# A unit table's operations moved within a VectorE step: two groups around the first row maximum, one behind the seventh

## The chip, the cores and the metric

The kernel runs on one core of one Trainium2 chip. Five engines of a core work side by side, each from its own instruction stream and synchronised by semaphores: TensorE (PE: matmuls, with its weight loads as PEld), VectorE (DVE), ScalarE (ACT), GpSimd (POOL) and SyncE (SP, which here issues most DMAs). The metric is the device time of one execution in microseconds, as the median of several runs.

## The reference, cut to what matters

32 images of 224 x 224 pass through one transformer block:

- Patches: each image is cut into 1024 patches of 7 x 7, and each is projected to 64 features, with a bias and a position added. This gives `h`.
- Attention with one head: `q`, `k`, `v` are projections of `h`; the scores `q k^T / 8` of an image (1024 x 1024) go through a softmax along the keys, with rows masked out where the first feature of `q` or `k` is zero; the weighted sum of `v` is projected once more, added to `h`, and normalised over the 64 features.
- A mixture of 8 experts: `logits = x gate_w + gate_b`, softmax, and each of the 32,768 tokens goes to its best expert. A token's position is a running count of the tokens of that expert in front of it, over all images; past the capacity (5120) a token is dropped. An expert is `relu(x w1 + b1) w2 + b2` with 256 hidden features. The result is multiplied by the token's probability, cleaned of NaN and infinities, added to `x`, and normalised again.

```python
logits = x @ gate_w + gate_b
probs = jax.nn.softmax(logits, axis=-1)
idx = jnp.argmax(probs, axis=-1)
pos = (jnp.cumsum(one_hot, axis=0) * one_hot).sum(-1).astype(jnp.int32) - 1
kept = pos < C
hmid = jax.nn.relu(jnp.einsum('ecd,edf->ecf', buf, w1) + b1[:, None, :])
ybuf = jnp.einsum('ecf,efd->ecd', hmid, w2) + b2[:, None, :]
```

## The kernel before, in words

The work runs in steps. Step `b` treats several images at different stages at once: `max_turn`, `scores`, the exponentials and part of the weighted sum of image `b`; the row maxima of image `b + 1`; the products for `q` and `k` of image `b + 2`; the end of attention, the normalisation and the gate of image `b - 1`; the counting and the scatter of image `b - 2`. Each engine has a function `step` that issues its instructions for one step in an order written out by hand; there is no planner. Inside a step the loop runs over the eight row tiles `j` (or `k`) of an image, 128 rows each.

A step on TensorE opens with `max_turn` (L545, which turns the eight row maxima of VectorE), `positions` (L659 to L666, which reads the one-hot choice `oh` and its sum `ohs` of VectorE) and `qk_product` (L502). Then, for each row tile: `scores` (L553, L556), parts of `weighted_sum` (L569) and `max_scores` (L539). `max_scores` writes the scores of one row tile of the next image into `p_sm`, and the next `max_scores` waits for VectorE's `row_max` (L966), which reads all of it. `turn_sums` (L584) stands at `k == 1`; VectorE's `attend` waits for it, from `rs` (L988) to `tt` (L993). At `k == 2` stand `rows_turn` (L600), which waits for `tt`, and `turn_back` (L609), for which VectorE's `weigh` (`b_p`, L1130) waits.

The experts work inside the same steps, on chunks of four units of 256 tokens. A token row is scattered by GpSimd (L1307) to a region of its expert in `slots`; a chunk is loaded back with its experts' weights by SyncE's `load_chunk`. Which units a chunk takes stands in the table `tab`, which VectorE works out from the counts: for `TABLES` = 2, 4, ..., 30 this happens in step `b = TABLES + 2`, so in each even step from 4 to 32. I call these table steps, and the others plain steps. The table of image 31 comes last, at the end of step 33, and is not touched here.

A table has four groups, twelve operations in all, each of them followed by a wait for itself (`table(...)`), but for the one that writes `tab`: `full_units` (`t_f` L1057, `t_av` L1058, `t_cum` L1061, `t_c` L1063), `past_experts` (`t_ge` L1068, `t_da` L1071), `name_units` (`t_rd` L1078, `t_r` L1080, `tab` L1081) and `take_units` (`t_m` L1101, `t_x` L1102, `c_next` L1103). SyncE's `load_chunk` waits for `tab` before it reads a chunk's units from it.

VectorE's step begins with `shift` (L972), `probability`, `slot_index` (which ends with the counts that the table reads) and `qk_low` (`lo`, L959). Then follows the loop over `j`: at each `j` comes a row maximum; `split_low` (`xl`, L951, which waits for ScalarE's `xh`, L748) and `sum_of_squares` (`b_vs`, L1175) stand behind the one of `j == 0`, `attend` in front of the one of `j == 1`, `weigh` in front of `j == 2`, `scaled` behind `j == 2`, `sum_squares` (`vs`, L999) and `finite` behind `j == 3`, `to_numbers` behind 4, `gate_logits` (`lb` L1010) and `residual_sum` behind 5, `gate_gaps` (`ld`, L1017) and `centre` behind 6, `gate_choice` (the one-hot) behind 7.

GpSimd's step scatters (L1307), adds the residual (`uc`, L1280, which waits for `tt`), scatters on, makes `ve` (L1290, waits for `vs`) and `rstd` (L1291), writes finished rows out (L1319) and makes `rows` (L1297).

Of the kernel before, what the change touches and what calls it, by code (L numbers as in the profile page):

```python
# [71 lines left out]
TABLES = sorted(set(IMAGE))  # L72
# [11 lines left out]
def build(nc, x, posT, wqk, wide, deep, w, out):  # L84
    slots = nc.dram_tensor("slots", (SLOTS, ROW), F32, kind="Internal").ap()
    with ExitStack() as ctx:
# [801 lines left out]
        def _(dve):  # L888
# [73 lines left out]
            def row_max(n, p, j):  # L962
                dve.wait_ge(sm_done, NT * n + j + 1)
                if j == 0:
                    after(dve, mt_done, n - 1)
                dve.tensor_reduce(mx[:, p, j:j + 1], flat(max_place(n, j)), AX.X, ALU.max).then_inc(max_done, 1)  # L966
# [217 lines left out]
            def step(b, c, third, has):  # L1184
                par = c % 2
                q = 1 - par
                m, back, done = [chunk_of(b - i) if b <= NB else None for i in range(3)]
                inside = m is not None or back is not None
                if has(0):
                    shift(b, par)  # L1190
                if has(-2):
                    probability(b - 2, par)
                    slot_index(b - 2, par)
                if has(2):
                    qk_low(b + 2, par, c % 3, third(0))
                for j in range(NT):
                    if j == 1 and inside and has(-1):
                        attend(b - 1, q)
                    if back is not None and j == 2:
                        weigh(back)  # L1200
                    if has(1):
                        row_max(b + 1, q, j)
                    if j == 1 and not inside and has(-1):
                        attend(b - 1, q)
                    if b - 2 in TABLES[:-1]:
                        if j == 1:
                            full_units(b - 2)
                        if j == 2:
                            past_experts(b - 2)
                        if j == 3:  # L1210
                            name_units(b - 2)
                        if j == 4:
                            take_units(b - 2)
                    if j == (0 if has(0) else 3) and has(3):
                        split_low(b + 3)
                    if has(-1):
                        if j == 3:
                            sum_squares(b - 1)
                        if j == 5:
                            gate_logits(b - 1)  # L1220
                        if j == 6:
                            gate_gaps(b - 1)
                        if j == 7:
                            gate_choice(b - 1)
                    if done is not None:
                        if j == 0:
                            sum_of_squares(done)
                        if j == 2:
                            scaled(done)
                    if back is not None:  # L1230
                        if j == 3:
                            finite(back)
                        if j == 4:
                            to_numbers(back)
                        if j == 5:
                            residual_sum(back)
                        if j == 6:
                            centre(back)

                if b - 2 == TABLES[-1]:  # L1240
                    full_units(b - 2)
                    past_experts(b - 2)
                    name_last(b - 2)
# [176 lines left out]
```

## Time and profile before

| | |
|---|---|
| median of 3 runs | 1161.47 us (1160.88 to 1163.07) |
| the profiled execution | 1161.18 us, its span 1159.4 us |
| granted TensorE clock, mean | 0.946 |
| TensorE (PE) busy | 1032.9 us, 89% of the span |
| VectorE (DVE) busy | 897.3 us, 77% |
| ScalarE (ACT) busy | 726.6 us, 63% |
| GpSimd (POOL) busy | 694.8 us, 60% |
| row maxima (L966, `mx<-p_sm`) | 252 of 1219 ns, 307.1 us busy, 82.0 us of idle time in front |

Busy time is the time in which an engine had an instruction in work; matmuls are pipelined and their ends are modelled, so a busy TensorE may still have waited a little. The page's chain follows the work that ended last back from the end of the execution; its shares say where time spent less would show. In a timeline each row is one instruction or a merged run of them (`x4` is four); a bracket at its end names idle time of the engine in front of it, and what ended it.

### The profile page before, as it was taken

The numbers are of one execution on the slowest core, as the hardware profiler recorded it, in microseconds if no ns is written. First come the engines' busy times: TensorE is split into PE (matmuls) and PEld (weight loads), VectorE is DVE, ScalarE is ACT, GpSimd is POOL, SyncE is SP. The second block draws the span as 40 slices with busy tenths as digits, with TensorE's granted clock in tenths as the row PEclk, the third lists the DMA queues.
The fourth block names the chain that finished last, engine by engine and source line by source line (L and its number), as shares of the span: only waits on it lengthen the run. The fifth ranks groups of instructions, "written<-read, shape, count | busy, mean of one in ns | idle before, by whom it ended". The sixth has DMA issues, their size and how long they took to land.

```text
span 1159.4 us, 18858 instructions
## 1 busy us (share of the span) xinstructions
PE 1032.9 (89%) x5534; PEld 583.4 (50%) x5534; DVE 897.3 (77%) x1843; ACT 726.6 (63%) x1141; POOL 694.8 (60%) x694
## 2 busy tenths in 40 slices
PE   4899999999999999999999999999999999755650
PEld 3455555555555555555555555555555554433320
DVE  5567787789898988888898989898888887554452
ACT  2355455667777777776777777777777667534540
POOL 0014445447776676766766767766676767775665
PEclk9999999999999999999999999999999999756765
DMA  5324335444444443535344444444353513034300
GB/s 127 96 69 108 95 89 141 109 103 111 120 122 109 111 125 95 152 86 151 94 124 117 112 108 113 124 122 110 95 138 81 151 37 92 20 100 125 92 18 9
DMA packets 76732, 118.93 MB, mean 103 GB/s; under 512 B 16652, under 2 KB 52959, under 8 KB 76630
## 3 DMA queue, kind: packets, MB, share of 16 engines
q1 hardware_dynamic: 59798, 100.61, 34.9%
q0 software_dynamic: 16832, 17.11, 4.8%
q8 instruction: 45, 0.74, 0.3%
q14 instruction: 57, 0.47, 0.1%
HBM read 49.64 MB, written 18.11 MB: 58 GB/s over the span
## 4 chain that ended last, share of the span: by engine, by line
PE 56%; DVE 24%; issue 10%; ACT 4%; another core or an unknown queue 2%; POOL 2%; DMA 1%; SPq 1%; POOLq 0%; DVEq 0%; ACTq 0%
PE p_u L569 15%; PE p_st L553 9%; DVE mx L966 8%; PE p_st L556 7%; PE p_sm L539 5%; PE p_misc L502 4%; PE p_misc L525 4%; PE p_misc L632 3%; PE p_misc L648 2%; PE p_misc L584 2%; ACT xh L748 1%; POOL out L1319 1%; DVE ld L1017 1%; ACT b_h L806 1%
## 5 line engine op out<-in xcount | busy, mean ns | idle before, releaser
L1307 POOL DMA_INDIRECT slots<-rows,idx x256 | 260.8, 1019 | 218.4 <-issue 149.4
L966 DVE TENSOR_REDUCE mx<-p_sm 128x1 f32<-128x1024 f32 x252 | 307.1, 1219 | 82.0 <-PE p_sm L539 74.8
L765 ACT ACTIVATE pT<-p_st 128x1024 f32<-128x1024 f32 x256 | 262.0, 1023 | 168.5 <-PE p_st L556 124.4
L1319 POOL DMA_INDIRECT out<-b_o,b_ix x270 | 285.4, 1057 | 112.7 <-issue 72.7
L569 PE MATMUL p_u<-pT,vv 128*64 128x512 f32 x1024 | 262.7, 612 | 0.0
L553 PE MATMUL p_st<-mQ,sK 128*128 128x512 f32 x512 | 184.9, 442 | 4.9 <-ACT pT L765 3.0
L556 PE MATMUL p_st<-mR,sR 72*128 72x512 f32 x512 | 162.3, 398 | 0.0
L539 PE MATMUL p_sm<-sK,mQ 64*128 64x512 f32 x252 | 130.9, 520 | 6.0 <-DVE mx L966 3.4
L553 PEld LDWEIGHTS p_st<-mQ,sK 128*128 128x128 f32 x512 | 79.9, 190 | 103.5 <-issue 79.6
L539 PE MATMUL p_sm<-hi,mQ 64*128 64x512 f32 x252 | 130.7, 519 | 0.0
L556 PEld LDWEIGHTS p_st<-mR,sR 72*128 72x128 f32 x512 | 97.7, 191 | 23.1
L569 PEld LDWEIGHTS p_u<-pT,vv 128*64 128x64 f32 x1024 | 56.5, 135 | 96.1 <-issue 85.2
L806 ACT ACTIVATE b_h<-p_misc,b_w 128x256 f32<-128x256 f32 x244 | 95.5, 475 | 8.0 <-PE p_misc L632 3.5
L1280 POOL TENSOR_TENSOR uc<-tt,hh 128x576 f32<-128x576 f32 x32 | 42.1, 1317 | 81.5 <-DVE tt L993 80.1
L539 PEld LDWEIGHTS p_sm<-sK,mQ 64*128 64x128 f32 x252 | 46.9, 186 | 86.8 <-issue 66.8
L743 ACT ACTIVATE hi<-p_misc 128x1024 fp32r<-128x1024 f32 x32 | 32.8, 1024 | 80.5 <-PE p_misc L502 52.2
L632 PE MATMUL p_misc<-b_xT,b_w 64*128 64x256 f32 x488 | 74.9, 428 | 6.3 <-issue 2.9
L525 PE MATMUL p_misc<-w_px,xt 114*128 114x137 f32 x504 | 76.6, 296 | 0.0
L525 PEld LDWEIGHTS p_misc<-w_px,xt 114*128 114x128 f32 x504 | 63.7, 192 | 15.5 <-issue 15.5
L584 PEld LDWEIGHTS p_misc<-w_j,uu 128*128 128x128 f32 x512 | 62.0, 192 | 5.0 <-ACT uu L770 2.5
L632 PEld LDWEIGHTS p_misc<-b_xT,b_w 64*128 64x128 f32 x488 | 45.3, 199 | 34.1 <-issue 24.4
L584 PE MATMUL p_misc<-w_j,uu 128*128 128x73 f32 x512 | 61.1, 272 | 1.2 <-ACT uu L770 1.2
(189 smaller groups left out, 1557.8 us busy)
## 6 DMA issues: line engine op xcount, KB each, us to landing
b_w<-in_w SPq DMA_DIRECT2D x136, 193.5 KB
mQ<-hi SPq DMA_DIRECT2D x64, 256.0 KB
b_in<-slots SPq DMA_DIRECT2D x136, 66.0 KB
sK<-hi SPq DMA_DIRECT2D x32, 256.0 KB
sK<-lo SPq DMA_DIRECT2D x32, 256.0 KB
mR<-lo SPq DMA_DIRECT2D x32, 256.0 KB
sR<-hi SPq DMA_DIRECT2D x32, 256.0 KB
xt<-in_x SPq DMA_DIRECT2D x32, 196.0 KB
```

Source lines behind the costliest of these rows:

```text
L525: last = pe.matmul(projected(n, r)[:, j // 2, (j % 2) * GP:(j % 2 + 1) * GP], xt[0:KTOK, p, t * P:(t + 1) * P], w_px[:, :], start=True, st ...
L539: last = pe.matmul(max_place(n, j)[:, a, :], mQ[t][h, j * P:(j + 1) * P], keys[h, a * HALF:(a + 1) * HALF], start=True, stop=True)
L553: pe.matmul(p_st[:, a, :], sK[t][:, k * P:(k + 1) * P], mQ[t][:, a * HALF:(a + 1) * HALF], start=True, stop=False)
L556: last = pe.matmul(p_st[:, a, :], sR[p][0:D + NT, k * P:(k + 1) * P], mR[p][0:D + NT, a * HALF:(a + 1) * HALF], start=False, stop=True)
L569: last = pe.matmul(p_u[c:c + D, a, :], vv[:, p, k, :], pT[k % 4][:, a * HALF:(a + 1) * HALF], start=(r == 0), stop=(r == 3))
L584: last = pe.matmul(p_misc[:, j // 4, (j % 4) * GT:(j % 4 + 1) * GT], uu[:, j * P:(j + 1) * P], w_j[:, :], start=True, stop=True)
L632: pe.matmul(place[:, u, v * UNIT:(v + 1) * UNIT], b_w[h, r, v, u, f * P:(f + 1) * P], b_xT[h, v, :], start=True, stop=True).then_inc(b_h_d ...
L765: act.activation(pT[k % 4][:, :], flat(p_st), ACT.Exp).then_inc(exp_done, 1)
L806: act.activation(b_h[:, f, u, v, :], place[:, u, v * UNIT:(v + 1) * UNIT], ACT.Relu, bias=b_w[:, r, v, u, W1C + HB * D + f:W1C + HB * D + ...
L966: dve.tensor_reduce(mx[:, p, j:j + 1], flat(max_place(n, j)), AX.X, ALU.max).then_inc(max_done, 1)
L1307: pool.indirect_dma_start(slots, bass.IndirectOffsetOnAxis(ap=idx[:, p, j:j + 1], axis=0), rows[:, p, j, :], None, bounds_check=SLOTS - 1, ...
L1319: pool.indirect_dma_start(out_rows, bass.IndirectOffsetOnAxis(ap=b_ix[:, o, j:j + 1], axis=0), b_o[:, o, j, :], None, bounds_check=T - 1, ...
```

## The change

Inside VectorE's loop over `j`, in table steps, three of the four groups are issued elsewhere. `full_units` moves from behind row maximum 1 to in front of row maximum 0; `past_experts` from behind row maximum 2 to right behind row maximum 0 (in front of `split_low`, `sum_of_squares` and `attend`); `take_units` from behind row maximum 4 to behind row maximum 6. `name_units` stays behind row maximum 3. No instruction is added, removed or altered.

```diff
@@ in VectorE's step, loop over j
                     if back is not None and j == 2:
                         weigh(back)
+                    if j == 0 and b - 2 in TABLES[:-1]:
+                        full_units(b - 2)
                     if has(1):
                         row_max(b + 1, q, j)
+                    if j == 0 and b - 2 in TABLES[:-1]:
+                        past_experts(b - 2)
                     if j == 1 and not inside and has(-1):
                         attend(b - 1, q)
                     if b - 2 in TABLES[:-1]:
-                        if j == 1:
-                            full_units(b - 2)
-                        if j == 2:
-                            past_experts(b - 2)
                         if j == 3:
                             name_units(b - 2)
-                        if j == 4:
+                        if j == 6:
                             take_units(b - 2)
                     if j == (0 if has(0) else 3) and has(3):
                         split_low(b + 3)
```

## Rows read from the trace of the kernel before

**Rows 1.** The page's chain that ended last, share of the span by engine.

```profile
PE 56%; DVE 24%; issue 10%; ACT 4%; another core or an unknown queue 2%; POOL 2%; DMA 1%; SPq 1%; POOLq 0%; DVEq 0%; ACTq 0%
```

**Rows 2.** The chain in order of time, step 8: start us, us, what.

```profile
262.31 0.69 DVE b_vs L1175
...
285.68 1.48 PE p_misc L502 x6
```

**Rows 3.** TensorE's timeline, table step 16: start us, us, instruction, idle before.

```profile
503.10 0.71 PE L502 MATMUL p_misc<-xh,w_qkh 114*128 114x512 f32 x2
...
507.47 0.50 PE L539 MATMUL p_sm<-sK,mQ 64*128 64x512 f32 x1
...
513.34 0.66 PE L600 MATMUL p_misc<-c_wide,b_x 128*128 128x128 f32 x4
...
517.08 0.50 PE L539 MATMUL p_sm<-sK,mQ 64*128 64x512 f32 x1
...
533.85 0.20 PE L661 MATMUL p_sm<-acc,ones 128*128 128x64 bf16 x1 [0.16 <-issue]
...
534.12 0.70 PE L502 MATMUL p_misc<-xh,w_qkh 114*128 114x512 f32 x2
```

**Rows 4.** TensorE's timeline, L502 at both ends of plain step 23.

```profile
721.17 0.71 PE L502 MATMUL p_misc<-xh,w_qkh 114*128 114x512 f32 x2
...
751.41 0.71 PE L502 MATMUL p_misc<-xh,w_qkh 114*128 114x512 f32 x2
```

**Rows 5.** VectorE's timeline, table step 16.

```profile
506.52 1.22 DVE L959 TENSOR_TENSOR lo<-p_misc,hi 128x1024 fp32r<-128x1024 f32 x1
...
508.01 1.22 DVE L966 TENSOR_REDUCE mx<-p_sm 128x1 f32<-128x1024 f32 x1 [0.27 <-PE p_sm L539]
...
509.72 1.22 DVE L951 TENSOR_TENSOR xl<-xr,xh 50x1024 fp32r<-50x1024 f32 x1 [0.48 <-ACT xh L748]
...
512.24 0.76 DVE L993 TENSOR_TENSOR tt<-p_misc,rm 128x576 f32<-128x576 f32 x1
...
512.92 1.22 DVE L966 TENSOR_REDUCE mx<-p_sm 128x1 f32<-128x1024 f32 x1
...
514.05 0.40 DVE L1057 TENSOR_SCALAR t_f<-t_cnt 128x8 uint32<-128x8 uint32 x1
...
515.20 0.69 DVE L1130 TENSOR_TENSOR b_p<-p_misc,b_in 128x512 f32<-128x512 f32 x1
...
516.94 0.22 DVE L1068 TENSOR_TENSOR t_ge<-c_wide,t_c 128x64 f32<-128x64 f32 x1
...
517.39 0.20 DVE L1179 RECIPROCAL b_rs<-b_sd 128x8 f32<-128x8 f32 x1
...
518.24 1.22 DVE L966 TENSOR_REDUCE mx<-p_sm 128x1 f32<-128x1024 f32 x1
...
526.21 0.22 DVE L1010 TENSOR_TENSOR lb<-lg,c_wide 128x64 f32<-128x64 f32 x1
...
529.26 1.52 DVE L1017 TENSOR_TENSOR ld<-lb,lm 128x64 f32<-128x64 f32 x1
```

**Rows 6.** VectorE's timeline, table step 32.

```profile
1003.56 0.16 DVE L1057 TENSOR_SCALAR t_f<-t_cnt 128x8 uint32<-128x8 uint32 x1
```

**Rows 7.** VectorE's timeline, plain step 17.

```profile
544.55 0.76 DVE L993 TENSOR_TENSOR tt<-p_misc,rm 128x576 f32<-128x576 f32 x1
```

**Rows 8.** TensorE's timeline, plain step 17.

```profile
545.46 0.63 PE L600 MATMUL p_misc<-c_wide,b_x 128*128 128x128 f32 x4 [1.02 <-DVE tt L993]
```

**Rows 9.** GpSimd's timeline, table step 16.

```profile
520.79 0.30 POOL L1290 TENSOR_SCALAR ve<-vs 128x8 f32<-128x8 f32 x1 [1.38 <-DVE vs L999]
...
526.05 0.97 POOL L1319 DMA_INDIRECT out<-b_o,b_ix  x1 [0.30 <-issue]
...
529.62 1.07 POOL L1297 TENSOR_TENSOR rows<-uc,rstd 128x512 f32<-128x512 f32 x1
```

**Rows 10.** Waits, whole span: who waited for whom, us, times, longest us.

```profile
DVE rs L988 <- remote: 6.2, 5, 1.4
```

## The prediction

> **What bounds the kernel now.** I read the page's chain first: TensorE holds 56% of it and VectorE 24% [rows 1], so both are on the path and the question is where each one is. The chain in order of time answers that: in a table step (an even step, in which VectorE also works out a part of the unit table) it enters VectorE at `b_vs`, just behind `xl`, and leaves it only at the step's end, for the first matmul of the next step [rows 2]. So in a table step whatever VectorE does between `tt` and the step's end is paid for.
>
> Then I set TensorE's timeline of a table step beside that of a plain one, from the first `qk_product` matmul (L502) to the next. Table step 16 takes 534.12 - 503.10 = 31.02 us [rows 3], plain step 23 takes 751.41 - 721.17 = 30.24 [rows 4]. Up to L600 the two run alike (513.34 - 503.10 = 10.24 us in step 16); the 0.78 us are lost behind it, as waits for row maxima that come late and, at the end, for the one-hot (L661 with its idle 0.16 [rows 3]). This 0.78 us is all that a faster VectorE can give back in one table step.
>
> VectorE's timeline of step 16 shows the room: it sits idle 0.27 us ahead of row maximum 0 (TensorE has not delivered the scores) and 0.48 us ahead of `xl` (ScalarE's `xh` is late) [rows 5]. Behind `xl` no row of the step names an idle time again. The table's work stands behind the idle places.
>
> **The change, part by part.** No instruction is added or removed: the same twelve small operations of a table are issued in another order, in 15 steps (4, 6, ..., 32). No DMA is moved; the DMA queue's loads wait for `tab`, which stays behind row maximum 3. Eleven steps (8 to 28) have the full pattern; I work out step 16.
>
> *`full_units` (four chained operations, each with its wait) goes ahead of row maximum 0.* Today it takes 515.20 - 514.05 = 1.15 us, of which `t_f` takes 0.40 [rows 5]. In step 32 `t_f` takes 0.16 [rows 6], so the group alone costs 1.15 - 0.24 = 0.91 us. What stretches `t_f` today stands right behind `tt`, where GpSimd's `uc` runs; `uc` waits for `tt` and so can't be at the new place. I take 0.91 there; 1.15 is the upper end.
> A short operation follows one of 1.22 us after 514.05 - 512.92 = 1.13 us [rows 5], so `t_f` starts at 506.52 + 1.13 = 507.65, the group ends at 508.56, and row maximum 0 starts there and not at 508.01: 0.55 us later. I cost that at nothing: TensorE needs this maximum only for row 1's scores, and L553, L556 and L584 stand ahead of those in its order. Without that cover it would cost up to 0.55.
>
> *`past_experts` (two operations) goes behind row maximum 0, ahead of `xl`.* It costs 517.39 - 516.94 = 0.45 us [rows 5]. Row maximum 0 lets it start at 508.56 + 1.13 = 509.69, so `xl` starts at 510.14 instead of 509.72: 0.42 us later. Of the 1.36 us put ahead of `xl`, 0.94 fall into the two idle times (0.75) and the overlap behind two long instructions. Queued behind are `b_vs` (ScalarE's `b_sd` waits for it, but spends its time on a table load just then) and `attend`, that is `tt`, for which TensorE's L600 and GpSimd's `uc` wait. `tt` ends at 512.24 + 0.76 + 0.42 = 513.42 [rows 5].
>
> *The price at L600.* In plain step 17 `tt` ends at 544.55 + 0.76 = 545.31 and L600, having waited, starts at 545.46: 0.15 us from one to the other [rows 7, 8]. So L600 starts at 513.42 + 0.15 = 513.57 instead of 513.34: 0.23 us of TensorE's time lost. Today L600 follows `tt` after 0.34, so `tt` can be 0.19 later for nothing. If nothing of the two groups were hidden, `tt` would be 1.36 us late and the loss 1.17; if all were hidden, 0.
>
> *What comes free behind it.* VectorE has 1.15 + 0.45 = 1.60 us less to do between `tt` and row maximum 3, so it comes to wait for TensorE there, as in a plain step. The row maximum follows L539 by 508.01 - 507.47 = 0.54 us [rows 3, 5] when it has to wait. L539 of row 3 stands at 517.08 and includes a wait; at a plain pace behind the later L600 it would come near 517.2, so row maximum 3 starts at 517.74 instead of 518.24: 0.50 us earlier. `vs`, and with it GpSimd's `ve` and, 8.83 us behind that, its `rows` [rows 9], come as much earlier.
>
> *`take_units` goes from behind row maximum 4 to behind row maximum 6*, still ahead of `ld`. `ld` takes 1.52 us today because it ends only with GpSimd's `rows` (529.62 + 1.07 = 530.69 against 529.26 + 1.52 = 530.78) [rows 5, 9]. `ld` then meets a `rows` that is 0.50 us earlier, and ends with it, at 530.28. From there to the one-hot nothing waits for anything else, so L661 comes at 533.35 instead of 533.85 and L502 at 533.62 instead of 534.12.
> By TensorE alone: 513.57 + 30.24 - 10.24 = 533.57. The two differ by 0.05, so a table step becomes 0.50 us shorter, which is 0.78 lost today, less 0.23 at L600, less 0.05.
>
> The Trainium skill speaks against the new place: "SBUF — State Buffer", section "SBUF: two separate sides", says that VectorE and GpSimd share one port pair under an exclusive lock, that a VectorE instruction with two inputs in SBUF falls under it against a GpSimd one that reads SBUF, and that the loser waits out the whole other instruction. The `ld` row bears the waiting out, though not that the first to start wins: `ld` starts 0.36 us ahead of `rows`. By the rule the table's operations, which have two such inputs, could wait out GpSimd's scatters at the new place; that is the first rival below.
>
> *The sum.* 11 steps x 0.50 = 5.5 us. The four other table steps I put at nothing together: step 6 has no such waits and loses about 0.2, steps 4 and 30 gain some tenths, and in step 32 VectorE idles anyway. The profiled execution takes 1161.18 us (span 1159.4); 1161.18 - 5.5 = 1155.7, and the median of the runs lies 0.29 above the profiled execution: 1156.0. The bounds per step: from +0.78 (nothing lost at L600) to 0.78 - 1.17 = -0.39 (nothing hidden), that is 8.6 us faster to 4.3 slower.
>
> **The rivals.**
> *Slower: the table's operations wait out a scatter.* The place is `full_units` and `past_experts` beside GpSimd's scatter DMAs; one of its DMA instructions takes 0.97 us [rows 9]. If one operation per table waits for a scatter, 0.8 us on average, `tt` ends 0.42 + 0.8 = 1.22 us late, L600 loses 1.22 - 0.19 = 1.03, and the step becomes 1.03 + 0.05 - 0.78 = 0.30 us longer: 11 x 0.30 = 3.3 us, 1161.5 + 3.3 = 1164.8. It decides where `tt` is later by more than 0.73 + 0.19 = 0.92 us. For it: `ld` and `t_f` wait for tensor instructions of GpSimd [rows 5, 9]. Against it: `lb`, with two inputs in SBUF, runs at 526.21 beside GpSimd's DMA of 526.05 and takes 0.22 us [rows 5, 9].
>
> *No change: the late semaphore.* In five steps `rs` waits for something that the profile calls remote, 6.2 us in all [rows 10]; in plain step 17 it makes `tt` late and L600 stands 1.02 us [rows 8]. What brings it the profile doesn't show, and the new order may meet it more often: five more at 1.02 eat 5.1 of the 5.5 us: 1161.1. Against it: on TensorE nothing ahead of L584, whose sums `rs` reads, is moved.
>
> *More than forecast.* The same five stalls vanish because plain steps now begin without a wait for the one-hot: 1156.0 - 5.1 = 1150.9. Only the coincidence speaks for it.
>
> **How the numbers follow.** Forecast 0.64, at 1156.0; its own range, with 0.3 to 0.75 us per step, is 1153 to 1158. Table operations held: 0.13. More late semaphores: 0.15. Fewer: 0.08. A measurement of this kernel tells about 0.2% (2.3 us) from no change, so faster means below 1159.15 and slower above 1163.8. Faster: 0.64 + 0.08, and 0.02 from mild cases of the second rival: 0.74. Slower: 0.11 of the first rival's 0.13. Same: the rest, 0.15. The range from 1150.9 to 1161.5 leaves out most of the first rival and the tails.
>
> **What would show it.** Right: in the table steps `t_f` takes 0.16 to 0.2 us and stands ahead of row maximum 0; the idle times of 0.27 and 0.48 us are gone; `tt` starts about 0.4 us later against L502 and L600 shows a wait of about 0.2; row maxima 3 to 5 show waits for L539; L502 to L502 falls from 31.02 to about 30.5; plain steps keep 30.24. Wrong: L600 waits over 0.7 us, table operations of over 0.5 us ahead of `xl`, L661 still idle for the one-hot, or more than five `rs` rows with a remote wait.

## The result, and the profile after

The changed kernel takes 1177.67 us in the median of 10 runs (1171.74 to 1184.35), the kernel before beside it 1161.17 (10 runs, 1159.34 to 1165.32): a ratio of 1.0139, with a 95% interval from 1.0111 to 1.0167. I had forecast 1156.0 with a range up to 1161.5. The profiled execution of after took 1170.61 us (span 1168.8), less than any of the ten.

**What was meant to happen in a table step did happen, up to one wait.** TensorE's and VectorE's timelines of step 16 after, to be read against [rows 3] and [rows 5]:

```profile
505.66 0.71 PE L502 MATMUL p_misc<-xh,w_qkh 114*128 114x512 f32 x2
...
516.14 0.63 PE L600 MATMUL p_misc<-c_wide,b_x 128*128 128x128 f32 x4 [0.18 <-DVE tt L993]
...
529.50 1.20 PE L525 MATMUL p_misc<-w_px,xt 114*128 114x137 f32 x8
...
532.40 1.95 PE L648 MATMUL p_misc<-b_h,b_w 128*64 128x256 f32 x16 [0.78 <-issue]
...
536.59 0.27 PE L545 MATMUL p_sm<-c_wide,mx 128*8 128x128 f32 x1
536.70 0.20 PE L661 MATMUL p_sm<-acc,ones 128*128 128x64 bf16 x1
...
536.98 0.71 PE L502 MATMUL p_misc<-xh,w_qkh 114*128 114x512 f32 x2
```

```profile
510.21 0.16 DVE L1057 TENSOR_SCALAR t_f<-t_cnt 128x8 uint32<-128x8 uint32 x1
...
511.12 1.23 DVE L966 TENSOR_REDUCE mx<-p_sm 128x1 f32<-128x1024 f32 x1
...
512.72 1.22 DVE L951 TENSOR_TENSOR xl<-xr,xh 50x1024 fp32r<-50x1024 f32 x1
...
515.24 0.76 DVE L993 TENSOR_TENSOR tt<-p_misc,rm 128x576 f32<-128x576 f32 x1
...
520.28 1.22 DVE L966 TENSOR_REDUCE mx<-p_sm 128x1 f32<-128x1024 f32 x1 [0.38 <-issue]
```

`t_f` takes 0.16 us, the idle times of 0.27 and 0.48 are gone, L600 waits 0.18, row maximum 3 now waits 0.38 for TensorE, and L661 has no idle time. But the step still takes 536.98 - 505.66 = 31.32 us, because `down` (L648) waits 0.78 us, where before it had no wait in this step. Without that wait it would be 30.54, the forecast.

**What was not meant to happen** is in the waits of the whole span (who waited for whom, us in total, times, longest), the first row beside [rows 10]:

```profile
DVE rs L988 <- remote: 14.2, 11, 1.4
...
PE p_misc L648 <- issue: 9.7, 12, 1.3
```

and in the plain step 17 behind it, here of TensorE, VectorE and GpSimd in turn; L600 answers to [rows 8]:

```profile
542.81 1.90 PE L584 MATMUL p_misc<-w_j,uu 128*128 128x73 f32 x16
...
548.48 0.63 PE L600 MATMUL p_misc<-c_wide,b_x 128*128 128x128 f32 x4 [1.19 <-DVE tt L993]
```

```profile
546.89 0.21 DVE L988 RECIPROCAL rs<-p_misc 128x8 f32<-128x8 f32 x1 [1.31 <-remote]
```

```profile
541.05 0.97 POOL L1307 DMA_INDIRECT slots<-rows,idx  x1 [3.33 <-issue]
...
544.88 0.97 POOL L1307 DMA_INDIRECT slots<-rows,idx  x1 [0.30 <-issue]
```

L584 ends at 542.81 + 1.90 = 544.71. `rs` reads only L584's sums and VectorE is idle, yet it starts at 546.89, 2.18 us behind. I call this a late report: the matmuls are recorded as done, and the engine that waits for them learns of it much later. TensorE itself isn't held there: in before, its instructions between L584 and L600 start at the same distances from L502 in the late step 17 as in step 23, which is not late, to within 0.01 us. The late report now happens in all ten plain steps from 9 to 27 (and in step 26), where before it happened in four of them (9, 11, 17 and 25, and in step 26). L600, which waits for `tt` behind it, stands 11.6 us in the ten plain steps, where it stood 4.3.

L648's wait has the same root one engine further. `down` waits for ScalarE's `vv` (L757), and that for the L525 group:

```profile
531.62 0.38 ACT L757 ACTIVATE vv<-p_misc 128x252 f32<-128x252 f32 x1 [1.41 <-PE p_misc L525]
```

L525 ends at 529.50 + 1.20 = 530.70, `vv` starts 0.92 us behind; in step 16 of before it started 0.12 behind 526.90 + 1.20 = 528.10 (TensorE and ScalarE):

```profile
526.90 1.20 PE L525 MATMUL p_misc<-w_px,xt 114*128 114x137 f32 x8
```

```profile
528.22 0.38 ACT L757 ACTIVATE vv<-p_misc 128x252 f32<-128x252 f32 x1 [0.62 <-PE p_misc L525]
```

I add up each trace from L502 to L502, by kind of step. That leaves out what lies ahead of step 4 (142.6 us before, 139.2 after), steps 5 and 7, and what lies behind step 28 (251.2 and 252.7). Executions differ there by themselves: a second trace of the kernel before (`before_again`, below) has 139.5 and 257.0 us.

| us | 11 table steps 8 to 28 | 10 plain steps 9 to 27 | steps 4 and 6 |
|---|---|---|---|
| before | 342.9 | 310.9 | 55.9 |
| after | 346.7 | 316.7 | 57.6 |

The table steps carry 8.9 us of waits at L648 that were not there before. In three plain steps of before (15, 19 and 21) `down` did wait, 2.3 us in all, for the same reason: `vv` starts 0.89 to 0.93 us behind L525's end. After, these three waits are gone.

### The profile page after: what moved, and what is told of

Same layout as the page of the kernel before. It is cut to its first block, busy times and chain, and to the rows that moved or that the text cites. A ratio compares the mean times of both kernels' runs of the same rounds, so it can differ in the third digit from the quotient of the medians.

```text
span 1168.8 us, 18841 instructions
## 1 busy us (share of the span) xinstructions
PE 1025.6 (88%) x5534; PEld 581.4 (50%) x5534; DVE 903.1 (77%) x1843; ACT 729.7 (62%) x1141; POOL 696.0 (60%) x694
## 4 chain that ended last, share of the span: by engine, by line
PE 65%; DVE 14%; issue 11%; ACT 3%; another core or an unknown queue 3%; POOL 2%; DMA 1%; SPq 0%; POOLq 0%; DVEq 0%; ACTq 0%
PE p_u L569 16%; PE p_st L553 10%; PE p_st L556 8%; PE p_sm L539 7%; PE p_misc L525 6%; PE p_misc L632 4%; PE p_misc L648 4%; PE p_misc L502 3%; DVE mx L966 3%; PE p_misc L584 2%; PE p_misc L600 1%; DVE tt L993 1%; POOL out L1319 1%; ACT b_h L806 1%
## 5 line engine op out<-in xcount | busy, mean ns | idle before, releaser
L1307 POOL DMA_INDIRECT slots<-rows,idx x256 | 257.9, 1007 | 226.5 <-issue 156.7
L1319 POOL DMA_INDIRECT out<-b_o,b_ix x270 | 287.2, 1064 | 109.9 <-issue 70.0
L553 PE MATMUL p_st<-mQ,sK 128*128 128x512 f32 x512 | 183.5, 440 | 6.3 <-ACT pT L765 3.3
L539 PE MATMUL p_sm<-sK,mQ 64*128 64x512 f32 x252 | 130.6, 518 | 6.5 <-DVE mx L966 4.7
L553 PEld LDWEIGHTS p_st<-mQ,sK 128*128 128x128 f32 x512 | 79.4, 189 | 104.8 <-issue 84.2
L539 PE MATMUL p_sm<-hi,mQ 64*128 64x512 f32 x252 | 130.3, 517 | 0.0
L539 PEld LDWEIGHTS p_sm<-sK,mQ 64*128 64x128 f32 x252 | 46.7, 185 | 86.3 <-issue 64.4
L632 PE MATMUL p_misc<-b_xT,b_w 64*128 64x256 f32 x488 | 72.7, 418 | 5.3 <-issue 2.0
L525 PE MATMUL p_misc<-w_px,xt 114*128 114x137 f32 x504 | 76.6, 296 | 0.0
L525 PEld LDWEIGHTS p_misc<-w_px,xt 114*128 114x128 f32 x504 | 63.7, 192 | 15.6 <-issue 15.6
L584 PEld LDWEIGHTS p_misc<-w_j,uu 128*128 128x128 f32 x512 | 62.0, 192 | 5.0 <-ACT uu L770 2.5
L648 PE MATMUL p_misc<-b_h,b_w 128*64 128x256 f32 x432 | 54.2, 394 | 11.4 <-issue 9.7
L584 PE MATMUL p_misc<-w_j,uu 128*128 128x73 f32 x512 | 61.1, 272 | 1.1 <-ACT uu L770 1.1
```

Of the source, the lines that this page charges most:

```text
L525: last = pe.matmul(projected(n, r)[:, j // 2, (j % 2) * GP:(j % 2 + 1) * GP], xt[0:KTOK, p, t * P:(t + 1) * P], w_px[:, :], start=True, st ...
L539: last = pe.matmul(max_place(n, j)[:, a, :], mQ[t][h, j * P:(j + 1) * P], keys[h, a * HALF:(a + 1) * HALF], start=True, stop=True)
L553: pe.matmul(p_st[:, a, :], sK[t][:, k * P:(k + 1) * P], mQ[t][:, a * HALF:(a + 1) * HALF], start=True, stop=False)
L584: last = pe.matmul(p_misc[:, j // 4, (j % 4) * GT:(j % 4 + 1) * GT], uu[:, j * P:(j + 1) * P], w_j[:, :], start=True, stop=True)
L632: pe.matmul(place[:, u, v * UNIT:(v + 1) * UNIT], b_w[h, r, v, u, f * P:(f + 1) * P], b_xT[h, v, :], start=True, stop=True).then_inc(b_h_d ...
L1307: pool.indirect_dma_start(slots, bass.IndirectOffsetOnAxis(ap=idx[:, p, j:j + 1], axis=0), rows[:, p, j, :], None, bounds_check=SLOTS - 1, ...
```

## Why the reports come late: where GpSimd's scatters fall

GpSimd's timeline gave the lead. In every plain step L584 ends 7.7 us behind L502. In step 17 after, the fourth slot scatter begins at 544.88, 0.17 us behind that end. Before, in steps 17 and 23 (late and not late), it began here:

```profile
541.80 1.01 POOL L1307 DMA_INDIRECT slots<-rows,idx  x1 [0.30 <-issue]
...
728.85 1.02 POOL L1307 DMA_INDIRECT slots<-rows,idx  x1 [0.30 <-issue]
```

with L584's end at 541.86 and 728.90 (TensorE's rows):

```profile
539.96 1.90 PE L584 MATMUL p_misc<-w_j,uu 128*128 128x73 f32 x16
...
727.00 1.90 PE L584 MATMUL p_misc<-w_j,uu 128*128 128x73 f32 x16
```

So before, the scatter began 0.05 to 0.08 us ahead of the end in nine of the ten plain steps, and three of the nine had the late report; in the tenth, step 25, it began 0.08 behind, and the report was late. After, it begins 0.07 to 0.18 behind the end, and the report is late each time.

What moved it is the very wait that the change was to remove. VectorE's step opens with `shift` (L972), which waits for `max_turn` (L545). Before, TensorE ran L545 at 533.42 and then stood for the one-hot until L661 at 533.85 [rows 3], so `shift` had a start of 0.30 us on L502 (TensorE and VectorE before):

```profile
533.42 0.27 PE L545 MATMUL p_sm<-c_wide,mx 128*8 128x128 f32 x1 [0.17 <-DVE mx L966]
```

```profile
533.82 1.22 DVE L972 TENSOR_TENSOR mR<-p_sm,c_neg 8x1024 fp32r<-8x1024 f32 x1
```

After, L661 follows L545 by 0.11 us, and `shift` starts only 0.08 ahead of L502:

```profile
536.90 1.22 DVE L972 TENSOR_TENSOR mR<-p_sm,c_neg 8x1024 fp32r<-8x1024 f32 x1 [0.25 <-issue]
```

`slot_index` and GpSimd's scatters follow from there: the first scatter comes 541.05 - 536.98 = 4.07 us behind L502, where it came at 3.85. Nothing ahead of L584 is moved on TensorE, but everything is moved against it.

At L525 it is the fifth output scatter (L1319) in step 16 after:

```profile
530.88 0.97 POOL L1319 DMA_INDIRECT out<-b_o,b_ix  x1 [0.30 <-issue]
```

It begins 0.18 us behind the end of L525; before, 0.54 behind, with no late report:

```profile
528.64 0.97 POOL L1319 DMA_INDIRECT out<-b_o,b_ix  x1 [0.30 <-issue]
```

**Theory:** a GpSimd scatter that begins within some tenths of a microsecond of the end of a matmul group makes that group's report late, and the change pushes two scatters there. **Rivals:** the table's operations themselves or the place of `take_units`; the sum of the transfers, wherever the scatters lie; the bytes of `load_chunk`. Two other things that begin at the end of L584 are not it by themselves: in the plain steps of before, late or not, ScalarE's table load (L831) begins 0.07 to 0.09 us ahead of that end and SyncE's load of `xr` 0.12 to 0.14 behind it.

As a condition, the theory is too simple in both directions. In steps 15, 19 and 21 of before no scatter begins within 0.9 us of the end of L525 (one that began some 1 us ahead is just over), and the report is late all the same; and scatters at the same small distance did no harm in other steps, as the third set shows. What the experiments test is whether the place of the scatters decides about the waits.

## The experiments

Each time is a median, with the ratio to the kernel before in the same rounds. Each set ran on a chip of its own. The kernel before took 1170.2 and 1170.0 us beside the first and third set, and 1162.8 and 1161.1 beside the second and fourth.

### First set: which part of the change, and the phase alone

**`e_front`**: the first two groups moved, `take_units` left where it was.

```diff
-                        if j == 6:
+                        if j == 4:
                             take_units(b - 2)
```

> The two groups ahead of and behind row max 0 moved, the last group left behind row max 4. Theory of the phase (TensorE's report of `turn_done`, L584, comes late by 1.2 us whenever GpSimd's fourth slot scatter of the step begins 7.8 us or later behind L502, and the front move brings every plain step there): the loss stays, 1171 to 1180 us, with a remote wait of 1.2 us or more at `rs` L988 in 9 or 10 of the plain steps 9 to 27, and L648's waits of 0.7 us in the table steps stay. Rival of the last group (its first operation now lies beside GpSimd's `rows`, and what follows is late): the loss goes with it, 1155 to 1162 us, at most five remote waits at `rs`.

Measured: 1187.74 us, 1.0157 (1.0120 to 1.0193). Eight of the ten plain steps, and step 22, have the remote wait at `rs` (12.2 us), a further one waits 0.64 us, and L648 waits 1.45 to 1.67 us in every table step, not 0.7. The time lies above the theory's range, which went by a kernel before of 1161 us. The loss stays without the last group's move, and the larger wait goes with a scatter in another place: an output scatter begins here 0.29 us ahead of L525's end (537.98 + 1.20 = 539.18), and `vv` starts 1.80 behind it. Rows of step 16 from TensorE, GpSimd and ScalarE:

```profile
537.98 1.20 PE L525 MATMUL p_misc<-w_px,xt 114*128 114x137 f32 x8
...
541.76 1.95 PE L648 MATMUL p_misc<-b_h,b_w 128*64 128x256 f32 x16 [1.47 <-issue]
```

```profile
538.89 0.97 POOL L1319 DMA_INDIRECT out<-b_o,b_ix  x1 [0.30 <-issue]
```

```profile
540.98 0.38 ACT L757 ACTIVATE vv<-p_misc 128x252 f32<-128x252 f32 x1 [1.94 <-remote]
```

**`e_take`**: only `take_units` moved.

```diff
-                        if j == 4:
+                        if j == 6:
                             take_units(b - 2)
```

> Only the last group moved, from behind row max 4 to behind row max 6; the first two stay where they were. Theory of the phase: VectorE's first half of the table step is as before, TensorE enters the plain steps as before, so 1159 to 1164 us and four to six remote waits at `rs`. Rival of the last group: 1168 to 1180 us, with most plain steps late.

Measured: 1175.55 us, 1.0046 (1.0024 to 1.0067). Six late plain steps, no wait of over 0.23 us at L648 in the table steps, but each of these (but for step 22, which has a late `rs`) is about 0.4 us longer than before: `t_x` now meets GpSimd's `rows` and takes 1.71 us, and the rest of the group's time comes on top. So neither expectation holds in full: the time is the rival's, the count of late steps the theory's. The last group alone is a small loss of its own, and does not bring the late reports of all plain steps.

**`before_held`**: the kernel before, and on GpSimd one memset ahead of the four slot scatters in the plain steps.

```diff
+                if held:
+                    pool.memset(spare[:, :], 0.0)
                 for j in tiles:
```

> The kernel before with no operation of the table moved: on GpSimd, in the plain steps alone (done chunk, no table), one memset of 128x64 stands ahead of the four slot scatters, about 0.2 us. Theory of the phase: the fourth scatter, before at 7.68 us behind L502 in the plain steps that were not late, begins at 7.85 or later, so 9 or 10 of the 10 plain steps have the remote wait of 1.2 us instead of four: 6 x 1.2 = 7 us more, 1165 to 1171 us. Rivals (the order on VectorE itself makes the reports late): 1160 to 1163 us, four or five late steps.

Measured: 1169.22 us, 0.9991 (0.9976 to 1.0007). All ten plain steps are late (12.7 us), with the table's order untouched, but the scatter moved by only 0.02 us, to 7.70 behind L502, and the kernel before is no faster on this chip. Inconclusive, as the place hardly changed; that all ten are late here and four in the first trace, at almost the same place, fits an old phase on the edge. No trace of the kernel before was taken on this chip; `before_again` below, on another on which it also takes 1170 us, has nine late steps.

**`after_three`**: the changed kernel, three slot scatters ahead of `residual` and not four.

```diff
-                    scatter(b - 2, par, range(4))
+                    scatter(b - 2, par, range(3))
                     residual(b - 1, 1 - par)
-                    scatter(b - 2, par, range(4, NT))
+                    scatter(b - 2, par, range(3, NT))
```

> The changed kernel with three instead of four slot scatters of GpSimd ahead of `residual` (L1280), in every step with a finished chunk; the fourth comes behind it. Theory of the phase: nothing of GpSimd's DMA begins near L584's end (7.74 us behind L502), so the remote wait at `rs` goes in all ten plain steps, 10 x 1.2 = 12 us less than the changed kernel, while L648's waits (11 x 0.77) stay: 1161 to 1169 us. Rival (the late report comes of the spreads of q and k alone, or of the table's operations): 1171 to 1182 us with the remote waits still there.

Measured: 1190.79 us, 1.0174 (1.0143 to 1.0205). The remote waits at `rs` are gone in all plain steps, as the theory has it, and so are those at L648 in steps 8 to 28; the time is longer all the same, above both theories' figures. In the table steps the last scatter comes 1.3 us later, and other reports are now late: in step 16 a row maximum waits 1.32 us for L539, in step 17 an exponential 1.85. Moving the scatters is enough to move the late reports; it need not be a gain.

### Second set: the two scatters moved out of the way

**`after_again`** is the changed kernel, as the base.

> The changed kernel itself, as the base of the three runs beside it. Where the kernel before takes 1161 us it should take 1171 to 1184 us; where the kernel before is itself late in most plain steps (its fourth scatter at 7.68 to 7.70 us behind L502 lies on the edge), and takes 1167 to 1174 us, it should stand about 8 us above it. All ten plain steps 9 to 27 with a remote wait at `rs`, 0.7 to 0.9 us at L648 in the table steps.

Measured: 1179.99 us, 1.0125 (1.0071 to 1.0179).

**`after_hold4`**:

```diff
-                    scatter(b - 2, par, range(4))
+                    scatter(b - 2, par, range(3))
+                    pool.wait_ge(b_vs_ready, done + 1)
+                    scatter(b - 2, par, range(3, 4))
                     residual(b - 1, 1 - par)
```

> The changed kernel, with GpSimd's fourth slot scatter held until `b_vs` (L1175) is done, so that it begins at 8.7 us or later behind L502 instead of 7.8 to 8.1, and is over before `residual` can start at 10.0. Theory of the place (TensorE's report of L584 is late when GpSimd puts a scatter into the transfers at the end of that group): no remote wait at `rs` in the plain steps, which go from 31.6 to 30.5 us, 10 x 1.1 = 11 us less than the changed kernel; L648's waits stay. Rival (the reports come late from the sum of the transfers, wherever the scatter lies): the same time as the changed kernel within 3 us, with late reports of L584 or of the groups behind it.

Measured: 1164.97 us, 1.0012 (0.9980 to 1.0044), 15 us less than `after_again`. GpSimd, VectorE and TensorE in step 17 (L584 ends at 540.39):

```profile
542.04 0.97 POOL L1307 DMA_INDIRECT slots<-rows,idx  x1 [1.80 <-DVE b_vs L1175]
```

```profile
541.16 0.20 DVE L988 RECIPROCAL rs<-p_misc 128x8 f32<-128x8 f32 x1
```

```profile
542.89 0.66 PE L600 MATMUL p_misc<-c_wide,b_x 128*128 128x128 f32 x4
```

The scatter begins 1.65 us behind L584's end, `rs` has no wait, and L600 none. The ten plain steps take 306.0 us, where after had 316.7 and `after_again` 316.3. L648's waits are all there (8.3 us). The theory's 11 us are there in the plain steps (10.2 against `after_again`); 4.6 more come from the table steps, where `after_again` has three late `rs` and this trace none.

**`after_out4`**:

```diff
-                    spread_out(done, range(5))
+                    spread_out(done, range(4))
                     norm_rows(b - 1, 1 - par)
-                    spread_out(done, range(5, NT))
+                    spread_out(done, range(4, NT))
```

> The changed kernel, with four instead of five output scatters of GpSimd ahead of `rows` (L1297); the fifth, which began 0.2 us behind the end of the second L525 group in the table steps, comes behind `rows`. Theory of the place: L648's waits in the table steps go, 11 x 0.77 = 8.5 us less than the changed kernel, and the remote waits in the plain steps stay. Rivals: `rows` now lies beside VectorE's operations at the end of the step and costs what the wait gave (no change within 2 us); or the late report comes of load_chunk's transfers, and L648 still waits 0.7 us or more.

Measured: 1164.98 us, 1.0019 (0.9992 to 1.0047), again 15 us less. No table step waits over 0.15 us at L648 any more (338.7 us for the eleven, 8.0 less than after), and against expectation only two plain steps have the remote wait, though the fourth scatter lies at 7.92 in most of them; `rs` waits 0.5 us there in four others. So that scatter's start alone doesn't decide; what else does, this trace doesn't show. The profiled execution took 1154.84 us, the shortest of all of this kernel, so the usual one may have more late steps.

**`after_both`** has both edits.

> The changed kernel with both: the fourth slot scatter held until `b_vs`, and four output scatters ahead of `rows`. Theory of the place: 11 + 8.5 = 19 us less than the changed kernel, which brings out the forecast gain of the moved groups: 2 to 6 us below the kernel before where that takes 1161 us. Rival (late reports from the sum of the transfers, they only move to other groups): within 4 us of the changed kernel.

Measured: 1153.24 us, 0.9929 (0.9901 to 0.9956): 26.75 us below `after_again` and 0.7% below the kernel before, more than the 19 us and the 2 to 6 us expected; the third set shows that the same edits help the kernel before as well. The chain of waits shows what is left, beside [rows 1]:

```profile
PE 71%; DVE 11%; issue 8%; ACT 4%; POOL 3%; another core or an unknown queue 2%; DMA 1%; SPq 1%; POOLq 0%; DVEq 0%; ACTq 0%
```

### Third set: the same two edits without the change

**`before_both`** and, beside it, **`after_both2`** (`after_both` again).

> The kernel before, its table's groups where they were, with GpSimd's two edits alone: the fourth slot scatter held until `b_vs`, four output scatters ahead of `rows`. Theory (the moved groups give 0.25 to 0.5 us per table step once TensorE's reports are on time): 1155 to 1160 us where the kernel before takes 1161, 3 to 5 us above the changed kernel with the same two edits. Rival (the moved groups are worth nothing, and all of the gain is GpSimd's): within 1 us of the changed kernel with both.

> The changed kernel with both edits of GpSimd once more, beside the one above on the same chip: 1151 to 1156 us, 0.993 of the kernel before.

Measured: 1160.07 us for `before_both`, 0.9905 (0.9881 to 0.9928), and 1164.63 for `after_both2`, 0.9965 (0.9946 to 0.9984). Both expectations fall: with the reports on time, the kernel with the table's groups in the old place is the faster one here, by 4.6 us. Its chain is TensorE's almost alone:

```profile
PE 80%; issue 5%; another core or an unknown queue 4%; ACT 4%; DVE 2%; POOL 2%; SPq 1%; DMA 1%; POOLq 0%; ACTq 0%; DVEq 0%
```

GpSimd's edit gives the old order what the change was to give: with four output scatters ahead of it `rows` comes a DMA earlier, and the table steps take 339.3 us (340.5 in `after_both2`).

Its table steps also bound the theory. In step 16 the third scatter begins 0.11 us behind L584's end (507.82 + 1.91 = 509.73), and `rs` starts 0.73 behind it without a wait; steps 12, 20, 24 and 28 are alike. GpSimd, TensorE and VectorE:

```profile
509.84 0.97 POOL L1307 DMA_INDIRECT slots<-rows,idx  x1 [0.31 <-issue]
```

```profile
507.82 1.91 PE L584 MATMUL p_misc<-w_j,uu 128*128 128x73 f32 x16
```

```profile
510.46 0.20 DVE L988 RECIPROCAL rs<-p_misc 128x8 f32<-128x8 f32 x1
```

So a scatter at the end of the group is not enough. In steps 8 to 28 of all the traces here, a report of L584 that was 2 us late came only where the fourth scatter of the step began between 0.09 us ahead of the end and 0.33 behind it, and never with the third there. Why the fourth, no run shows.

**`after_quiet`** leaves out all but the first 8 columns of the weights from the sixth chunk on, so its experts compute with what lies in the buffers:

```diff
-                    sp.dma_start(b_w[:, r, v, u, :], w[bass.ds(e[k], 1), :, :].rearrange("a k f -> (a k) f"))\
+                    few = slice(0, 8 if c >= NBUF else W1C + W2C)
+                    sp.dma_start(b_w[:, r, v, u, few], w[bass.ds(e[k], 1), :, few].rearrange("a k f -> (a k) f"))\
```

> The changed kernel, with the weights of all chunks from the sixth on cut to their first 8 columns in load_chunk (the rest is left out, so the experts compute with what lies in the buffers). Theory (load_chunk's transfers and GpSimd's output scatters together make the reports of L525 late; at L584 no weights are loaded): L648's waits of 0.7 us in the table steps 12 to 30 go, the remote waits at `rs` in the plain steps stay: 1163 to 1172 us. Rival 1 (GpSimd's scatters alone do it): L648's waits stay too, 1171 to 1182 us. Rival 2 (all late reports come of the sum of the bytes): both go, 1150 to 1160 us.

Measured: 1185.34 us, 1.0136 (1.0107 to 1.0165). L648's waits stay (0.8 to 1.5 us in the table steps), seven plain steps have the remote wait at `rs`. The first rival's figures hold best, though the time lies above its range. The bytes of the weights are not the cause; the number of transfers was not changed.

**`before_again`** is the kernel before, for its trace on this chip.

> The kernel before, for its trace on this chip: the number of plain steps with a remote wait at `rs` (four on the first chip) should account for what its time differs from 1161 us, at 1.2 us each.

Measured: 1170.46 us, and

```profile
DVE rs L988 <- remote: 11.3, 9, 1.3
```

Nine late plain steps here against four in the first trace; the ten take 318.7 us against 310.9, 7.8 more, which is most of 1170.46 - 1161.18. The five more at the 1.2 us expected would be 6.0, and L600's waits for `tt` are 9.9 us against 4.3. So most of the difference is late reports of L584, and not all of it. Whether the chip decides how many steps are late, or the single execution, two traces can't tell; the medians of each set differ by set.

### Fourth set: what stayed open

**`before_out4`** is the kernel before with the edit of `after_out4` alone.

> The kernel before with four instead of five output scatters ahead of `rows`, and the fourth slot scatter where it was. Theory: with `rows` 1.3 us earlier `ld` (L1017) no longer waits for it, TensorE enters the plain steps 0.2 to 0.3 us earlier against GpSimd, whose first four scatters then lie as in the changed kernel (fourth at 7.9), so that the plain steps have the remote wait and the table steps fall to 30.8 us: 1158 to 1166 us, 4 to 8 us above the kernel before with both edits. Rival (the place of the fourth scatter matters only together with the moved groups): within 2 us of both edits.

Measured: 1164.70 us, 1.0026 (1.0001 to 1.0051). The time against the kernel before hardly moves, but the plain steps have the change's late reports without the change. Step 17, GpSimd and VectorE (L502 at 538.68, L584 ending at 546.42):

```profile
546.60 0.97 POOL L1307 DMA_INDIRECT slots<-rows,idx  x1 [0.30 <-issue]
```

```profile
548.59 0.21 DVE L988 RECIPROCAL rs<-p_misc 128x8 f32<-128x8 f32 x1 [1.29 <-remote]
```

`rows` comes earlier and no longer holds VectorE, TensorE enters the plain step without a wait for the one-hot, the fourth scatter falls to 7.92 behind L502, 0.18 behind L584's end, and nine of ten plain steps are late (315.3 us). Not an operation of the table was moved. With the fourth scatter held as well, and nothing else altered, the kernel takes 1152.13 us in the same rounds (`before_both2`, below), 12.6 less and not 4 to 8, and the plain steps 305.2: this pair isolates the fourth scatter's place.

**`after_both8`**: `after_both`, with the groups moved only where a chunk is at work; steps 4 and 6 keep the old order. **`before_both2`** is `before_both` again.

```diff
+                    ahead = inside and b >= 8
-                    if j == 0 and b - 2 in TABLES[:-1]:
+                    if j == 0 and ahead and b - 2 in TABLES[:-1]:
                         full_units(b - 2)
...
+                        if j == 1 and not ahead:
+                            full_units(b - 2)
```

> The changed kernel with both edits of GpSimd, and the table's groups moved only in the steps that have a chunk at work (8 to 30); steps 4 and 6 keep the order of before. Theory: steps 4 and 6 together fall from 57.8 to 55.9 us, and the rest stays, so 2 us less than the changed kernel with both edits, and within 2 us of the kernel before with both edits. Rival (the groups' early place costs in every step): 2 us or more above the kernel before with both edits.

> The kernel before with both edits of GpSimd, once more, on this chip: 0.988 to 0.993 of the kernel before where that is late in most plain steps, 0.993 to 0.997 where it is late in four.

Measured: 1154.47 us, 0.9933 (0.9910 to 0.9956), and 1152.13, 0.9923 (0.9894 to 0.9953). Steps 4 and 6 fall from 57.7 (`after_both`) to 55.9 us, as expected, and the two kernels can't be told apart: the eleven table steps take 337.9 and 339.6, the plain ones 305.3 and 305.2. `after_both` was not run in these rounds, so what the 1.8 us are worth in the median stays open, and the ratio of `before_both2` is a little below the 0.993 expected where the kernel before takes 1161 us.

**`after_plain4`**: in the plain steps the fourth scatter comes behind `residual`, and a plain DMA stands in its place.

```diff
+                    if b % 2:
+                        pool.dma_start(aside[b * P:(b + 1) * P, :], c_wide[:, 0:ROW]).then_inc(aside_done, 16)
                     residual(b - 1, 1 - par)
```

> The changed kernel, with an added plain DMA of 128 rows from a constant to a scratch, issued by GpSimd in the plain steps where the fourth slot scatter stood; the fourth scatter comes behind `residual`. Theory (any DMA that GpSimd issues at the end of L584's group makes its report late): reports of L584 2 us late and remote waits of 1.2 us in the plain steps 9 to 27. Rival (it is the writing of the indirect scatter's 128 descriptors): no remote wait, as with the fourth scatter moved alone (late by 0.6 us at most).

Measured: 1186.68 us in one run. In step 17 the plain DMA runs across L584's end (551.52), and `rs` starts 0.81 us behind that without a wait:

```profile
551.36 0.61 POOL L1332 DMA_DIRECT2D aside<-c_wide  x1
```

```profile
552.33 0.21 DVE L988 RECIPROCAL rs<-p_misc 128x8 f32<-128x8 f32 x1
```

No plain step from 9 to 27 has the remote wait, so not any DMA of GpSimd does it; the rival's side, though this DMA is shorter and began 0.16 us ahead of the end. Six table steps have the wait in their place, and the plain steps still take 314.0 us, as TensorE now waits for ScalarE there (L553 4.9 us, L632 3.3). One run, so its time is not compared.

## Why the prediction was wrong, point by point

- *Durations, the idle times, `tt`.* Right: `tt` starts 515.24 - 505.66 = 9.58 us behind L502 where it had 9.14, 0.44 later against 0.42 forecast.
- *The price at L600.* Forecast 0.23; in step 16 L600 starts 516.14 - 505.66 = 10.48 us behind L502 where it had 10.24, 0.24 later, of which 0.18 show as a wait; right.
- *What comes free behind it.* Right in kind and size: with L648's waits and the late `rs` of step 26, which both kernels have at 1.2 to 1.3 us, taken off in full (an estimate), the eleven steps go from 341.5 to 336.6 us, some 5.0 less against 5.5 forecast. But `ld` is not what meets `rows` now: `t_m` does, takes 1.47 us and ends with it, at the same total.
- *The first rival* (the table's operations wait out a scatter). It did not come: `t_f` to `t_da` take 0.16 to 0.22 us in step 16. Its ground was partly misread: not all of the table's operations have two inputs. `t_f` and `t_m` read one tensor each, and yet `t_f` took 0.40 us before beside `uc`, and `t_m` 1.47 after beside `rows`.
- *"Plain steps keep 30.24."* **This step failed.** They take 31.45 to 31.91 us; the ten together 5.8 us more. The rival of the late semaphore named the place, and its "five more at 1.02", 5.1 us, is near what it cost, partly by luck: six more steps are late, at some 1.3 us each (7.7 us), and 2.3 us came back where the late reports of L525 in steps 15, 19 and 21 of before went. These three steps took 31.07 to 31.13 us before, so 30.24, read from step 23 alone, was not the pace of all plain steps. I gave the rival 0.15 because nothing ahead of L584 is moved on TensorE. That was the wrong question: the late report hangs on where GpSimd stands against TensorE, and I took away the wait that held the two together.
- *The sum of the table steps.* **It missed a term**: L648, 8.9 us in the eleven steps, a second late report (of L525) that no part of the prediction had. `down` had no wait in the table steps before, so I read nothing of what it waits for; its three waits in plain steps would have shown the late report of L525.
- *The four other table steps, put "at nothing together".* **Wrong in size**: steps 4 and 6 cost 1.7 us, and step 30, forecast to gain some tenths, 1.6 (from L545 to L545, 31.70 against 30.08). In step 4 after, L539 of row 2 ends at 149.94, a slot scatter begins 0.12 us behind that, and the row maximum comes 2.16 us behind it; the old order takes the cost back (`after_both8`). From TensorE, GpSimd and VectorE:

```profile
149.44 0.50 PE L539 MATMUL p_sm<-sK,mQ 64*128 64x512 f32 x1
```

```profile
150.06 0.98 POOL L1307 DMA_INDIRECT slots<-rows,idx  x1 [0.30 <-issue]
```

```profile
152.10 1.23 DVE L966 TENSOR_REDUCE mx<-p_sm 128x1 f32<-128x1024 f32 x1 [1.57 <-remote]
```

By the profiled executions: +3.8 in the table steps, +5.8 in the plain ones, +1.7 in steps 4 and 6, and -1.9 in the rest (the part ahead of step 4 alone -3.3, where the two traces of the kernel before differ by 3.1) make the +9.4 us between the spans. The medians stand 16.5 us apart, and the 7 us between are not traced to a step. The trace of `after_again`, 11.5 us longer than that of after, has 2.7 of them in the table steps (three late `rs`, one L648 of 1.46 us) and 9.1 ahead of step 4 and behind step 28.

The cause is shown to this point: GpSimd's edits alone bring the late reports of L584 (`before_out4`) and take late reports away (`after_hold4`, `after_out4`, `after_both`), and with these three edits the loss; `after_three` and `after_plain4` took them from the plain steps too, and other waits came in their place. Not settled is how a scatter delays a report. `after_out4`, where most scatters at 7.92 bring no wait or a short one, the table steps of `before_both`, where the third scatter does no harm 0.1 us behind the end, and the late reports of L525 in before with no scatter beginning there, say that the start of one scatter is not the whole condition. None of the three edits that help changes the number or the bytes of the transfers, so their sum alone is not the cause. SyncE's transfers by number, and a plain DMA of the scatter's length and start, were not tried.

## What to carry to other kernels

A wait that is removed may have been what kept two engines in step: before crediting it, read where the other engines' DMAs will fall against the groups whose results are waited for. Where a consumer starts 1 us or more behind the recorded end of the matmuls that it reads, with nothing in between, look at where GpSimd's scatters lie against that end, and try them elsewhere; moving one scatter was worth 15 us to the changed kernel, and with two moved the kernel before became 0.8 to 1.0% faster, no less than the changed one. If such waits come in some steps and not in others, the kernel sits on an edge, and every small change of order is judged by which side it falls on.

## What the runs showed of the hardware

- TensorE's reports can come 2 us behind the recorded end of the matmuls (2.18 at L584 with a scatter beginning 0.17 us behind the end; 0.92 at L525 with 0.18; 1.80 at L525 with one beginning 0.29 ahead), where 0.04 to 0.12 is the distance of `vv` from L525 in the table steps of before. A scatter that begins there is not enough: 0.11 behind the end of L584 in step 16 of `before_both`, `rs` started with no wait. The Trainium skill, "Perfetto Trace Analysis", section "Tensor Engine Instruction (MATMUL, LD_WEIGHTS)", says that the recorded end is an estimate and that the report goes out only once PSUM has acknowledged the writes; the rows agree in so far as the report and the end are two things, and no run here tells which of the steps behind the end is the late one.
- The same kernel before takes 1161 to 1163 us in the rounds of the result and of two sets, and 1170 in those of the two others, each set on its own chip; by the traces of the first profile and of `before_again` 7.8 us of it lie in the plain steps, where four and nine reports of L584 are late.
- A VectorE operation that begins 0.36 us ahead of GpSimd's `rows` can still end only with it: `t_m` after, from 531.49 with 1.47 us, against `rows` from 531.85 with 1.07. The same was seen of `ld` [rows 5, 9].
